# Attention position terms near the diagonal: shifted bf16 products through a scratch instead of fp32 table products

## The chip, the core and the metric

One core of a Trainium2 chip runs the whole program. It has TensorE (matrix products, results in PSUM banks of 512 fp32 columns), VectorE, ScalarE, GpSimd and SyncE, which issues the DMAs; each engine works through its own instructions in order and waits for others at semaphores. DMAs issued by SyncE go into one queue, served by 16 DMA engines. The metric is the device time of one execution in microseconds.

## The reference

A transformer block: layer norm and modulation, an attention with relative position terms, a gated residual, then a block of tree-routed feed-forwards. The change lies in the attention, for 2048 tokens, 16 heads of width 8 and positions clipped to 64 on either side:

```python
rel = jnp.arange(t)[None, :] - jnp.arange(t)[:, None]
rel_pos = jnp.clip(rel + ATT_SPAN, 0, 2 * ATT_SPAN - 1)
p2c_pos = jnp.clip(-rel + ATT_SPAN, 0, 2 * ATT_SPAN - 1)
scores = jnp.einsum('bhqd,bhkd->bhqk', Q, K) * scale
c2p = jnp.einsum('bhqd,shd->bhqs', Q, pos_key) * scale
c2p = jnp.take_along_axis(c2p, rel_pos[None, None, :, :], axis=-1)
p2c = jnp.einsum('bhkd,shd->bhks', K, pos_query) * scale
p2c = jnp.swapaxes(jnp.take_along_axis(p2c, p2c_pos[None, None, :, :], axis=-1), -1, -2)
probs = jax.nn.softmax(scores + c2p + p2c, axis=-1)
```

Far from the diagonal both position terms are constant along a row or a column. Within 64 positions of it every entry takes another of the 128 positions, so the products with the position tables must be shifted by one column from row to row. That part is what the change rewrites.

## The kernel before

The setup (`setup_phase`) makes the projections and writes them to scratches in DRAM: `q_stack`, `k_left_stack` and `k_right_stack` hold, per head, bf16 rows of 2048 tokens in which an fp32 number is split into three bf16 parts (57, 60 and 12 rows, and 48 for the common part); `ext_scratch` holds the fp32 position tables, and `qk_scratch` the fp32 queries and keys.

The attention (`attention_phase`) treats the 16 heads in a pipeline of two passes. In one iteration (`run(ha, pa, hb, pb)`) TensorE does pass a of head `ha`, which finds each row's maximum, and pass b of the head before, `hb`, which makes the scores again, has ScalarE take exponentials (L788) and multiplies by the values (L759). Two of the 17 iterations stand ahead of a loop (`iterations`), whose body holds two, and three behind it. `merged` interleaves both passes in 17 steps. Step 0 has only pass a; each later step has two halves of scores of pass b.

Pass a consists of 84 units, in the order of the list `ORDER`; a place in it is called a position. A unit fills one of three PSUM banks (`ring`), and another engine must empty the bank before the third unit behind it can start. The units are:
- 8 table units, T0 to T7 (L658): the fp32 products of the queries with the shifted table `at_tab`, four each (a profile counts two records for an fp32 product), which ScalarE copies to `at_c2p` (L794).
- 8 window units (L671, L679, L683): fp32 products of keys and table, bf16 products of queries and keys, and turns of `at_c2p`, added up in one bank, which ScalarE copies to `at_win` (L806) and VectorE reduces (L830).
- 4 strip units (L692), which border the window, and 64 far units (L699), which VectorE reduces out of the bank (L833).
The last position turns the row maxima (L704). VectorE splits them in three, and SyncE writes them as rows into the query stack of pass b (L558), where they are subtracted by the product itself. For the window GpSimd subtracts them (L613).

The tables are shifted by the DMA that loads them (`shifted`). Since eight partitions hold one token, each with another shift, GpSimd must clear in the loaded queries and keys (`at_diag`) all that belong to another shift (L591, `mask_classes`).

SyncE's order in one iteration is fixed by its code: with the last head's row turn done, 8 loads of stacks for pass a of the next head (L516, into `qa`, `la`, `ra`) and 8 of this head for pass b (`qb`, `lb`, `rb`); after all table units, `at_tab` and `at_diag` for the next head's queries (L512, L513), and after all window and strip units the same for its keys; then 6 rows of maxima (L558) and 4 stores of the context (L564).

## Time and profile before

| | |
|---|---|
| median of 3 runs | 1956.76 us (1955.02 to 1961.56) |
| the profiled execution | 1960.27 us |
| its span in the profile | 1958.5 us |
| first and last row turn (L704) | 137.8 and 1305.8 us |
| last product of values (L759) starts | 1350.7 us |
| TensorE busy | 1603.8 us, 82% |
| mean TensorE clock granted | 0.908 of full |

The span begins with the setup (to about 66 us), then comes the attention (to about 1352 us), then its output product and the feed-forwards. In the tables of the profile an engine's row gives busy microseconds; the number after "x" counts instructions; what stands in brackets behind a row of a timeline is how long the engine was idle before it and who ended that. A DMA's row on SyncE is the time of its issue only. In the windows, PEclk is the granted clock of TensorE (1.00 is 2.4 GHz, 0.50 is 1.2 GHz), and "DMA share" is the busy share of the 16 DMA engines.

### The profile page before, as it was taken

How to read it: one execution, taken by the hardware profiler on the slowest of the kernel's cores; microseconds unless marked ns; L12 is line 12 of the kernel's file. 1: busy time of each engine (PE TensorE's matmuls, PEld its weight loads, DVE VectorE, ACT ScalarE, POOL GpSimd, SP SyncE). 2: the span in 40 equal slices, each digit the busy share in tenths (PEclk: the TensorE clock that was granted, in tenths of full speed). 3: DMA queues.
4: the chain of work that ended last, by engine and by line, in shares of the span. 5: the costliest groups of instructions: out<-in, count | busy, mean ns of one | idle time of the engine just before them, and what ended most of it. 6: DMA issues, size and time to landing. Idle time of an engine off the chain costs nothing. (4 is left out here: it accounts for less than half of the span.)

```text
span 1958.5 us, 35452 instructions
## 1 busy us (share of the span) xinstructions
PE 1603.8 (82%) x12201; PEld 970.2 (50%) x12201; DVE 1216.2 (62%) x2071; ACT 1105.2 (56%) x2068; POOL 633.0 (32%) x484
## 2 busy tenths in 40 slices
PE   5389999899899898988989989988356666589996
PEld 3255445454454454544544545433145455457886
DVE  6285655555556546556555555542588999838885
ACT  1125555455455545545545555555067788837996
POOL 3244415414244053251440532431223342202111
PEclk9589999899999989999999999988567777789998
DMA  6833413315134133141341431200098898705443
GB/s 162 212 92 77 105 35 88 79 36 113 41 75 100 40 88 66 49 114 29 85 94 36 99 73 41 58 3 26 20 381 350 349 367 361 316 34 191 183 184 142
DMA packets 48354, 244.51 MB, mean 125 GB/s; under 512 B 12210, under 2 KB 20530, under 8 KB 35650
## 3 DMA queue, kind: packets, MB, share of 16 engines
q1 hardware_dynamic: 38978, 103.39, 22.5%
q0 software_dynamic: 9216, 138.94, 18.1%
q8 instruction: 107, 1.75, 0.4%
q14 instruction: 53, 0.43, 0.1%
HBM read 228.73 MB, written 13.17 MB: 124 GB/s over the span
## 5 line engine op out<-in xcount | busy, mean ns | idle before, releaser
L833 DVE TENSOR_REDUCE at_mx<-at_ring 128x1 f32<-128x416 f32 (+1 forms) x987 | 530.6, 588 | 237.2 <-PE at_ring L699 235.7
L788 ACT ACTIVATE at_prob<-at_scores 128x1024 f32<-128x1024 f32 x512 | 513.3, 1024 | 158.8 <-PE at_scores L733 155.5
L591 POOL TENSOR_TENSOR at_diag<-at_diag,at_class 128x2048 f32<-128x2048 f32 x32 | 144.9, 4527 | 738.8 <-DMA at_diag<-qk_scratch 738.8
L613 POOL TENSOR_SCALAR at_win<-at_win,at_mrow 128x384 f32<-128x384 f32 x256 | 313.2, 1249 | 46.9 <-DVE at_mrow L837 46.9
L830 DVE TENSOR_REDUCE at_mx<-at_win 128x7 f32<-128x448 f32 (+1 forms) x192 | 127.0, 665 | 268.7 <-ACT at_win L806 267.5
L1237 ACT ACTIVATE le_q_prod<-le_q_rows,le_q_hid 128x128 f32<-128x128 f32 x768 | 228.5, 389 | 97.8 <-DVE le_q_hid L1210 96.3
L759 PE MATMUL at_ctx<-at_prob,at_vh 128*32 128x512 f32 x2048 | 274.5, 608 | 2.2 <-ACT at_prob L788 0.4
L1301 PE MATMUL le_q_ps<-ident,le_q_prod 128*128 128x128 f32 x768 | 137.5, 354 | 114.3 <-ACT le_q_prod L1237 114.0
L806 ACT COPY at_win<-at_ring 128x512 f32<-128x512 f32 (+1 forms) x185 | 105.1, 568 | 213.8 <-PE at_ring L683 180.5
L658 PE MATMUL at_ring<-at_diag,at_tab 128*128 128x128 f32 x992 | 164.1, 315 | 53.1 <-DMA at_ra<-k_right_stack 30.9
L794 ACT COPY at_c2p<-at_ring 128x512 f32<-128x512 f32 x124 | 72.7, 586 | 214.4 <-PE at_ring L658 214.4
L658 PEld LDWEIGHTS at_ring<-at_diag,at_tab 128*128 128x128 f32 x992 | 137.9, 215 | 102.7 <-issue 72.7
L1301 PEld LDWEIGHTS le_q_ps<-ident,le_q_prod 128*128 128x128 f32 x768 | 122.4, 186 | 130.6 <-ACT le_q_prod L1237 130.1
L699 PE MATMUL at_ring<-at_la,at_qa 57*128 57x416 bf16 (+7 forms) x585 | 154.9, 319 | 19.7 <-ACT at_win L806 10.9
L699 PE MATMUL at_ring<-at_ra,at_qa 57*128 57x416 bf16 (+10 forms) x585 | 163.0, 326 | 9.0 <-ACT at_c2p L794 5.6
L739 PE MATMUL at_scores<-ident,at_win 128*128 128x128 f32 x736 | 144.1, 296 | 7.8 <-POOL at_win L613 7.6
L671 PE MATMUL at_ring<-at_diag,at_tab 128*128 128x128 f32 (+1 forms) x984 | 142.0, 287 | 9.8 <-DVE at_mx L833 2.7
L671 PEld LDWEIGHTS at_ring<-at_diag,at_tab 128*128 128x128 f32 x984 | 119.0, 191 | 56.4 <-DVE at_mx L833 50.5
L733 PE MATMUL at_scores<-at_qb,at_lb 60*128 60x512 bf16 (+3 forms) x512 | 128.6, 355 | 0.0
L733 PE MATMUL at_scores<-at_qb,at_rb 60*128 60x512 bf16 (+3 forms) x512 | 120.9, 346 | 0.0
L1202 DVE TENSOR_TENSOR le_q_prod<-le_q_rows,xf 128x2048 f32<-128x2048 f32 x48 | 109.9, 2289 | 14.4 <-DMA le_q_rows<-in_v_leaves,le_q_index 6.4
L699 PEld LDWEIGHTS at_ring<-at_la,at_qa 57*128 57x128 bf16 x585 | 47.5, 93 | 131.2 <-DVE at_mx L833 63.7
(232 smaller groups left out, 2062.2 us busy)
## 6 DMA issues: line engine op xcount, KB each, us to landing
at_diag<-qk_scratch SPq DMA_DIRECT2D x32, 1024.0 KB, 8.4
at_la<-k_left_stack SPq DMA_DIRECT2D x32, 240.0 KB
at_lb<-k_left_stack SPq DMA_DIRECT2D x32, 240.0 KB
at_qa<-q_stack SPq DMA_DIRECT2D x32, 228.0 KB
at_qb<-q_stack SPq DMA_DIRECT2D x32, 228.0 KB
at_ra<-k_left_stack SPq DMA_DIRECT2D x32, 192.0 KB
at_rb<-k_left_stack SPq DMA_DIRECT2D x32, 192.0 KB
at_tab<-ext_scratch SPq DMA_DIRECT2D x32, 184.0 KB, 4.5
```

Of the source, the lines that this page charges most:

```text
L591: nc.gpsimd.tensor_tensor(v, v, class_mask[:, None, :].to_broadcast([P, T // CL, CL]), ALU.mult).then_inc(tables_ok[w], 1)
L613: nc.gpsimd.tensor_scalar(near, near, mrow[:, pa, i:i + 1], None, ALU.subtract).then_inc(win_less, 1)
L658: last = nc.tensor.matmul(v[:, :, CL * c:CL * (c + 1)], tab[:, 0, col:col + P], toks[:, :, at:at + CL], start=(c == 0), stop=True, skip_gr ...
L671: nc.tensor.matmul(v[:, :, CL * c:CL * (c + 1)], tab[:, 1, col:col + P], strided(diag[:, 1, k0 + CL * c:k0 + CL * (c + 1)], P, end - first ...
L699: last = nc.tensor.matmul(out[:, col:col + width], qa[rows, pa, P * i:P * (i + 1)], (la if is_left else ra)[rows, pa, k:k + width], start= ...
L733: return nc.tensor.matmul(scores[:, half, b, o:o + P * (e - i)], (lb if i > j else rb)[rows, pb, P * j:P * (j + 1)], qb[rows, pb, P * i:P ...
L739: return nc.tensor.matmul(scores[:, half, b, o:o + P], win[:, pb, i, off:off + P], ident[:], is_transpose=True, start=True, stop=True, ski ...
L759: last = nc.tensor.matmul(ctx_ps[32 * g:32 * (g + 1), :], vh[:, pb, j, :], prob[:, (2 * j + half) % 4, b * BANK:(b + 1) * BANK], start=(j ...
L788: nc.scalar.activation(prob[:, n % 4, :], scores[:, n % 2, :, :].rearrange("p b q -> p (b q)"), ACT.Exp, scale=SCALE).then_inc(exped, 1)
L833: nc.vector.reduce_max(mx[:, i, 6 + u:7 + u], bank(ha, pos)[:, 0:far_units(i)[u][0]], AX.X).then_inc(far_max, 1)
L1237: ins = nc.scalar.mul(prod2[:, s, l, :], rows[:, s, W2 + l * D:W2 + (l + 1) * D], hid[:, s, 2, l:l + 1])
L1301: end = nc.tensor.matmul(o, prod2[:, s, l, :], ident[:], is_transpose=True, start=False, stop=(l == LW - 1))
```

## The change

The fp32 table products and the masks go. In their place:

1. The setup writes the position tables as split bf16 rows (`pos_stack`) and no longer the fp32 tables, queries and keys. It writes zeros around the places of a new scratch, `skew_scratch`, that are filled later: 32 small stores.
2. A table unit (n below `N_TAB`) is now four bf16 products of 128 columns, one for each of four tiles of tokens, against the head's position rows (`at_pos`): even ones for the queries, odd ones for the keys. ScalarE copies the bank to one of four slots of `ext` and waits first until the slot's last store has landed (`ext_out`). GpSimd fills the other half of the slot's rows with the last or first value (`tail`). SyncE stores the slot to the scratch with a row pitch of 384 (`write_skew`).
3. `read_skew` reads the rows back with a pitch of 383, which shifts each row by one column: a group of four tiles for `c_win` in one DMA and for `p_win` in two.
4. A window unit consists of the products of queries and keys and of turns of `p_win`. VectorE adds `c_win` to it on the way to `at_win` and then reduces.
5. The order of pass a changes: table units come in pairs at positions 0, 5, 11 and 17, then 20 far units in a row, and the first window units stand at position 39. GpSimd's subtractions for pass b move to the next iteration, between the `tail` copies.
6. SyncE issues the 8 stores and 12 reads of a head behind the stack loads, which become 10 for pass a.

The diff, cut to its core:

```diff
@@ -71,18 +69,17 @@
...
-N_C2P = 8
+N_TAB = 2 * NT // TG
...
-N_NEAR = N_C2P + N_WIN + N_STRIP
-N_KEPT = N_WIN + N_STRIP
+N_NEAR = N_TAB + N_WIN + N_STRIP
...
@@ -167,11 +166,16 @@
...
+            zeros = zer[:].rearrange("p (a e) -> p a e", a=1)
+            for i in range(NT):
+                for w, (a0, a1) in enumerate(((0, P - 1), (2 * P, PITCH))):
+                    store(scratch["skew"][w, i, :, a0:a1].rearrange("(a r) e -> r a e", a=1), zeros[:, :, 0:a1 - a0])
+            for r in range(3):
+                sp.wait_ge(pos_parts, r + 1)
+                for w, order in enumerate((PART_B, PART_A)):
+                    for g in range(len(order)):
+                        if order[g] == r:
+                            store(scratch["pos"][:, g * DK:(g + 1) * DK, w, :], pos_part[:, r, w, :])
...
@@ -417,10 +420,10 @@
...
-        tab = sb("at_tab", [P, 2, TABW])
-        diag = sb("at_diag", [P, 2, T])
-        class_mask = sb("at_class", [P, CL])
-        c2p = sb("at_c2p", [P, 2, NT, P])
+        pos_tab = sb("at_pos", [P, 2, 2, R], BF16)
+        ext = sb("at_ext", [P, SLOTS_T, TG, 2 * P])
+        c_win = sb("at_c_win", [P, NT, WIN])
+        p_win = sb("at_p_win", [P, NT, WIN])
...
@@ -447,16 +453,18 @@
...
-        near = [[n] for n in range(N_C2P + N_WIN)]
...
+        groups = [([0, 1], 3), ([2, 3], 4), ([4, 5], 4), ([6, 7], 20)]
+        first = N_TAB
+        groups += [([first, first + 1], 5), ([first + 2, first + 3], 5)]
+        strip = first + N_WIN
+        groups += [([BLANK, strip, strip + 1], 5), ([first + 4, first + 5], 5), ([first + 6, first + 7], 5),
+                   ([BLANK, strip + 2, strip + 3], 8)]
+        assert sum(few for _, few in groups) == N_FAR
+        ORDER = [n for group, few in groups for n in (*group, *(next(far) for _ in range(few)))] + [N_UNITS]
         UNITS_TO = [sum(n != BLANK for n in ORDER[:pos + 1]) for pos in range(N_A)]
...
-        weight = [0 if n == BLANK else 2 if n < N_C2P else 4 if n < N_C2P + N_WIN else 1 for n in ORDER]
+        weight = [0 if n == BLANK else 2 if N_TAB <= n < N_TAB + N_WIN else 1 for n in ORDER]
...
@@ -507,10 +515,30 @@
...
+            def skewed(w, group, rows, at):
+
+                first, last = rows
+                src = scratch["skew"][w, group * TG:(group + 1) * TG, first:last, :]
+                (tile, _), (row, _), (one, _) = src.ap
+                return bass.AP(src.tensor, src.offset + at, [[row - one, last - first], [tile, TG], [one, WIN]])
+
+            def write_skew(ha, u):
+
+                slot, (group, w) = u % SLOTS_T, divmod(u, 2)
+                lo = P - 1 if w == 0 else 0
+                sp.wait_ge(ext_full, ha * N_TAB + u + 1)
+                sp.dma_start(scratch["skew"][w, group * TG:(group + 1) * TG, :, lo:lo + 2 * P].rearrange("i r e -> r i e"),
+                             ext[:, slot, :, :]).then_inc(ext_out[slot], 16)
+
+            def read_skew(ha, group):
+
+                tiles = slice(group * TG, (group + 1) * TG)
+                for u in (2 * group, 2 * group + 1):
+                    sp.wait_ge(ext_out[u % SLOTS_T], (ha * N_TAB // SLOTS_T + u // SLOTS_T + 1) * 16)
+                sp.dma_start(c_win[:, tiles, :], skewed(0, group, (0, P), P - 1)).then_inc(c_in[group], 16)
+                sp.dma_start(p_win[0:SPAN, tiles, :], skewed(1, group, (0, SPAN), P - 1 - SPAN)
+                             ).then_inc(p_in[group], 16)
+                sp.dma_start(p_win[SPAN:P, tiles, :], skewed(1, group, (SPAN, P), P - 1)).then_inc(p_in[group], 16)
...
@@ -525,13 +553,14 @@
...
+                for base in (0, SPAN):
+                    sp.dma_start(pos_tab[base:base + ROW_QK, p, :, :],
+                                 scratch["pos"][bass.ds(h, 1)].rearrange("a r w s -> (a r) w s")).then_inc(stack_a[p], 16)
...
-            load_tables(0, 0)
             load_stacks_a(0, 0)
-            load_tables(0, 1)
...
@@ -544,13 +573,14 @@
...
                     load_stacks(ha, pa, qb, lb, rb, stack_b)
-                    if not (isinstance(ha, int) and ha == H - 1):
-
-                        sp.wait_ge(c2p_kept, (ha + 1) * N_C2P)
-                        load_tables(ha + 1, 0)
-
-                        sp.wait_ge(win_kept, (ha + 1) * N_KEPT)
-                        load_tables(ha + 1, 1)
+                    if hb is not None:
+
+                        sp.wait_ge(m_turned, ha)
+                    for u in range(N_TAB):
+                        write_skew(ha, u)
+                        if u % 2 and u > 1:
+                            read_skew(ha, u // 2 - 1)
+                    read_skew(ha, NT // TG - 1)
                     sp.wait_ge(m_split, 3 * (ha + 1))
                     for base in (0, SPAN):
...
@@ -579,38 +609,39 @@
...
-            def mask_classes(ha):
-                for w in range(2):
-                    pool.wait_ge(tables_in[w], (ha + 1) * 32)
-                    v = diag[:, w, :].rearrange("p (n t) -> p n t", t=CL)
-                    nc.gpsimd.tensor_tensor(v, v, class_mask[:, None, :].to_broadcast([P, T // CL, CL]), ALU.mult
-                                            ).then_inc(tables_ok[w], 1)
-
...
+            def tail(ha, u):
+
+                slot, at = u % SLOTS_T, (P - 1, P) if u % 2 == 0 else (P, 0)
+                pool.wait_ge(ext_kept, ha * N_TAB + u + 1)
+                pool.sem_inc(tail_asked, 1)
+                nc.gpsimd.tensor_copy(ext[:, slot, :, at[1]:at[1] + P],
+                                      ext[:, slot, :, at[0]:at[0] + 1].to_broadcast([P, TG, P])).then_inc(ext_full, 1)
+
...
+                if hb is not None:
+                    pool.wait_ge(maxed, hb + 1)
+                    pool.sem_inc(less_asked, 1)
+                    for i in range(TURNS[0]):
+                        less(hb, pb, i)
+                if ha is not None:
+                    if not isinstance(ha, int) or ha > 1:
+                        pool.wait_ge(pv, (ha - 1) * NT)
+                    nc.gpsimd.tensor_copy(vh[:, pa, :, 0:DK], keep["v_all"][:, :, bass.ds(ha * DK, DK)]
+                                          ).then_inc(v_ok, 1)
+                for u in range(N_TAB):
+                    if ha is not None:
+                        tail(ha, u)
+                    if hb is not None:
+                        for i in range(TURNS[u], TURNS[u + 1]):
+                            less(hb, pb, i)
             iterations(pool, run)
...
@@ -645,46 +678,34 @@
...
-                    pe.wait_ge(tables_ok[0], ha + 1)
-                    pe.wait_ge(stack_a[pa], loads_of(ha, pa) * 64)
-                if n < N_C2P:
-
...
-                    for c in range(4):
-                        col = KEY0 + P * half - CL * (4 * qh + c)
-                        at = P // 2 * qh + CL * c
-                        last = nc.tensor.matmul(v[:, :, CL * c:CL * (c + 1)], tab[:, 0, col:col + P],
-                                                toks[:, :, at:at + CL], start=(c == 0), stop=True,
-                                                skip_group_check=True)
-                elif n < N_C2P + N_WIN:
...
+                    group, w = divmod(n, 2)
+                    rows = slice(SPAN * (pos % 2), SPAN * (pos % 2) + ROW_QK)
+                    for i in range(TG):
+                        t = group * TG + i
+                        last = nc.tensor.matmul(out[:, i * R:(i + 1) * R], (la if w else qa)[rows, pa, P * t:P * (t + 1)],
+                                                pos_tab[rows, pa, w, :], start=True, stop=True, skip_group_check=True)
...
+                    for group in range(max(first * 4 // NT - (q == 0), 0), min((end + (q == 3) + TG - 1) // TG, NT // TG)):
+                        pe.wait_ge(p_in[group], (ha + 1) * 32)
...
-                    for c in range(4):
-                        col = QRY0 - CL * (4 * q + c)
-                        nc.tensor.matmul(v[:, :, CL * c:CL * (c + 1)], tab[:, 1, col:col + P],
-                                         strided(diag[:, 1, k0 + CL * c:k0 + CL * (c + 1)], P, end - first),
-                                         start=(c == 0), stop=False, skip_group_check=True)
...
+                    keys = slice(SPAN * (1 - q % 2), SPAN * (2 - q % 2))
+                    rows = slice(keys.start, keys.start + ROW_M)
...
-                                         start=False, stop=False, skip_group_check=True)
+                                         start=(i == first), stop=False, skip_group_check=True)
...
-                        last = nc.tensor.matmul(v[:, i - first, :], c2p[keys, q // 2, i, :], ident[keys, keys],
+                        j, c = i + (-1, 0, 0, 1)[q], P if q < 2 else 0
+                        last = nc.tensor.matmul(v[:, i - first, :], p_win[keys, j, c:c + P], ident[keys, keys],
...
@@ -787,25 +807,27 @@
...
+                        slot, at = n % SLOTS_T, 0 if n % 2 == 0 else P
+                        if n >= SLOTS_T or not (isinstance(ha, int) and ha == 0):
+
+                            act.wait_ge(ext_out[slot], (ha * N_TAB // SLOTS_T + n // SLOTS_T) * 16)
+                        nc.scalar.copy(ext[:, slot, :, at:at + P], bank(ha, pos).rearrange("p (i s) -> p i s", s=R)
+                                       ).then_inc(ext_kept, 1)
+                    elif N_TAB + N_WIN <= n < N_NEAR:
...
@@ -820,14 +842,28 @@
...
+                            if n < N_TAB + N_WIN:
+                                for group in range(first // TG, (end + TG - 1) // TG):
...
+                                banked = bank(ha, pos)[:, 0:SPAN * (end - first)].rearrange("p (i k) -> p i k", k=SPAN)
+                                nc.vector.tensor_tensor(kept, banked, c_win[:, first:end, SPAN * q:SPAN * (q + 1)], ALU.add
+                                                        ).then_inc(near_kept, 1)
+                                dve.wait_ge(near_kept, ha * N_WIN + n - N_TAB + 1)
...
```

SyncE in the first iteration with both passes. Before, from the last stack loads of pass b (`at_qb`, `at_lb`, `at_rb`) to the rows of maxima:

```order
L516 DMA at_qb<-q_stack 57x2048
L516 DMA at_lb<-k_left_stack 60x2048
L516 DMA at_rb<-k_left_stack 48x2048
L516 DMA at_rb<-k_right_stack 12x2048
L512 DMA at_tab<-ext_scratch 128x1x368 [waits c2p_kept]
L513 DMA at_diag<-qk_scratch 128x1x2048
L512 DMA at_tab<-ext_scratch 128x1x368 [waits win_kept]
L513 DMA at_diag<-qk_scratch 128x1x2048
L558 DMA at_qb<-at_mpart 1x16x128 [waits m_split]
```

The same place of the changed kernel (L544 are the stack loads, L530 the stores of the slots of `ext`, L538 to L541 the reads):

```order
L544 DMA at_qb<-q_stack 57x2048
L544 DMA at_lb<-k_left_stack 60x2048
L544 DMA at_rb<-k_left_stack 48x2048
L544 DMA at_rb<-k_right_stack 12x2048
L530 DMA skew_scratch<-at_ext 128x4x256 [waits ext_full,m_turned]
L530 DMA skew_scratch<-at_ext 128x4x256 [waits ext_full] x3
L538 DMA at_c_win<-skew_scratch 128x4x256 [waits ext_out1,ext_out0]
L539 DMA at_p_win<-skew_scratch 64x4x256
L541 DMA at_p_win<-skew_scratch 64x4x256
L530 DMA skew_scratch<-at_ext 128x4x256 [waits ext_full] x2
L538 DMA at_c_win<-skew_scratch 128x4x256 [waits ext_out3,ext_out2]
```

Where two pairs of loads for the next head stood, stores and reads of this head stand.

ScalarE at the beginning of the loop's body. Before, the first five table copies and the first exponentials:

```order
L794 COPY at_c2p<-at_ring 128x8x64 [waits unit]
L792 REGISTER_ALU
L794 COPY at_c2p<-at_ring 128x8x64 [waits unit]
L784 ISA
L787 REGISTER_ALU [waits score]
L788 ACTIVATE at_prob<-at_scores 128x1024 [waits pv]
L784 REGISTER_ALU
L788 ACTIVATE at_prob<-at_scores 128x1024 [waits pv,score]
```

The same place of the changed kernel, from the copy of T3 on (L817 are the table copies, L808 the exponentials):

```order
L817 COPY at_ext<-at_ring 128x4x128 [waits ext_out3,unit]
L812 REGISTER_ALU
L816 ISA [waits unit]
L817 COPY at_ext<-at_ring 128x4x128 [waits ext_out0]
L812 REGISTER_ALU
L817 COPY at_ext<-at_ring 128x4x128 [waits ext_out1,unit]
L804 ISA
L807 REGISTER_ALU [waits score]
L808 ACTIVATE at_prob<-at_scores 128x1024 [waits pv]
```

The copies of T4 and T5 stand together ahead of the first exponential, and each has a second wait, for a DMA (`ext_out0`, `ext_out1`).

TensorE at the beginning of that iteration, behind the row turn of the head before. Before:

```order
L704 MATMUL at_ring<-ident,at_mrow 16x128
L658 MATMUL at_ring<-at_diag,at_tab 128x8x16 x4
L699 MATMUL at_ring<-at_ra,at_qa 128x448
L658 MATMUL at_ring<-at_diag,at_tab 128x8x16 x4
```

Of the changed kernel:

```order
L688 MATMUL at_ring<-at_pos,at_qa 128x128 x4
L688 MATMUL at_ring<-at_pos,at_la 128x128 x4
L759 MATMUL at_scores<-ident,at_win 128x128 x2
L753 MATMUL at_scores<-at_qb,at_lb 128x256
L753 MATMUL at_scores<-at_qb,at_lb 128x512
L720 MATMUL at_ring<-at_ra,at_qa 128x416
```

The first two rows are T4 and T5; behind them comes the first half of scores of pass b, then a far unit.

## Rows read from the trace of the kernel before

**Rows 1.** The page's first part: busy us, share and instructions of each engine.

```profile
PE 1603.8 (82%) x12201; PEld 970.2 (50%) x12201; DVE 1216.2 (62%) x2071; ACT 1105.2 (56%) x2068; POOL 633.0 (32%) x484
```

**Rows 2.** Windows: busy us of each engine, granted clock, DMA share, GB/s.

```profile
700.00:800.00 100.00, 93.47 (x815) 50.30 (x810) 58.11 (x109) 59.29 (x73) 39.03 (x29) 1.00 0.35 80
...
688.00:692.00 4.00, 4.00 (x17) 3.31 (x16) 0.62 (x1) 0.59 (x1) 4.00 (x3) 0.50 0.18 34
```

**Rows 3.** The view of line L704: ns of one, first and last start.

```profile
L704 PE MATMUL at_ring<-ident,at_mrow x16: 269/269/372, 137.8 to 1305.8; 128*16 128x128 f32 x16
```

**Rows 4.** Timeline of TensorE: start us, us, line, operation, count, idle before.

```profile
606.25 0.27 PE L704 MATMUL at_ring<-ident,at_mrow 128*16 128x128 f32 x1 [1.47 <-DVE at_mrow L837]
...
609.23 1.16 PE L658 MATMUL at_ring<-at_diag,at_tab 128*128 128x128 f32 x8
...
617.70 0.22 PE L699 MATMUL at_ring<-at_la,at_qa 57*128 57x128 bf16 x1
617.76 0.28 PE L699 MATMUL at_ring<-at_ra,at_qa 57*128 57x288 bf16 x1
...
639.96 1.16 PE L671 MATMUL at_ring<-at_diag,at_tab 128*128 128x128 f32 x8
641.05 0.40 PE L679 MATMUL at_ring<-at_la,at_qa 48*128 48x64 bf16 x8
...
681.28 0.27 PE L704 MATMUL at_ring<-ident,at_mrow 128*16 128x128 f32 x1 [1.47 <-DVE at_mrow L837]
...
687.66 2.07 PE L658 MATMUL at_ring<-at_diag,at_tab 128*128 128x128 f32 x8 [3.33 <-issue]
...
763.46 0.27 PE L704 MATMUL at_ring<-ident,at_mrow 128*16 128x128 f32 x1 [1.47 <-DVE at_mrow L837]
```

**Rows 5.** Timeline of ScalarE: the first two exponentials of a head.

```profile
617.98 1.94 ACT L788 ACTIVATE at_prob<-at_scores 128x1024 f32<-128x1024 f32 x2 [0.17 <-PE at_scores L733]
```

**Rows 6.** Groups by line, 137 to 1350 us: count, busy, mean ns, idle before.

```profile
L833 DVE TENSOR_REDUCE at_mx<-at_ring 128x1 f32<-128x416 f32 (+1 forms) x961 | 516.5, 588 | 208.7 <-PE at_ring L699 207.3
```

**Rows 7.** Timeline of SyncE: start us, us of issue, the DMA.

```profile
27.97 0.41 SPq L157 DMA_DIRECT2D ext_scratch<-su_ext  x1
37.00 0.39 SPq L157 DMA_DIRECT2D qk_scratch<-su_qkT  x1
...
602.22 0.54 SPq L512 DMA_DIRECT2D at_tab<-ext_scratch  x1
...
614.53 0.27 SPq L516 DMA_DIRECT2D at_qa<-q_stack  x1
...
620.39 3.73 SPq L516 DMA_DIRECT2D at_lb<-k_left_stack  x1
...
625.12 0.97 SPq L516 DMA_DIRECT2D at_rb<-k_right_stack  x1
...
629.23 0.58 SPq L513 DMA_DIRECT2D at_diag<-qk_scratch  x1
```

**Rows 8.** Timeline of GpSimd: its masks, idle before, and what ended that.

```profile
120.59 4.52 POOL L591 TENSOR_TENSOR at_diag<-at_diag,at_class 128x2048 f32<-128x2048 f32 x1 [9.83 <-DMA at_diag<-qk_scratch]
...
610.08 4.52 POOL L591 TENSOR_TENSOR at_diag<-at_diag,at_class 128x2048 f32<-128x2048 f32 x1 [39.10 <-DMA at_diag<-qk_scratch]
...
645.78 4.54 POOL L591 TENSOR_TENSOR at_diag<-at_diag,at_class 128x2048 f32<-128x2048 f32 x1 [11.39 <-DMA at_diag<-qk_scratch]
```

**Rows 9.** Windows of 5 us behind the stack loads; the last two columns are DMA.

```profile
630.00:635.00 5.00, 5.00 (x49) 2.21 (x49) 2.73 (x6) 3.03 (x4) 4.39 (x5) 1.00 1.04 233
...
640.00:645.00 5.00, 4.87 (x49) 3.04 (x49) 2.72 (x6) 3.25 (x4) 0.00 (x0) 1.00 0.19 77
```

**Rows 10.** The page's sixth part: DMAs, KB each, median us to landing.

```profile
at_qb<-at_mpart SPq DMA_DIRECT2D x96, 4.0 KB, 2.2
...
ext_scratch<-su_ext SPq DMA_DIRECT2D x1, 383.0 KB, 3.0
```

152 lines of the change are left out of this document (58 added, 94 removed).

## The prediction

> **What bounds the kernel now.** I read the page's busy table first: TensorE is the fullest engine, 82% of the span, VectorE has 62%, ScalarE 56%, GpSimd 32% [rows 1]. A stretch of 100 us inside the attention sharpens that: TensorE 93.5 us, VectorE 58.1, ScalarE 59.3, GpSimd 39.0 [rows 2]. Then I took the one product that closes a head's first pass, the turn of the row maxima (L704): 16 of them from 137.8 to 1305.8 us, 77.9 us a head [rows 3]. Three in a row stand at 606.25, 681.28 and 763.46: a head takes 75.0 us, and 82.2 when the loop's body starts anew. The surplus of 7.2 is a gap of 3.33 us and then half clock: eight records of a table unit take 2.07 us after the gap and 1.16 before it, at a granted clock of 0.50 [rows 2, 4]. So inside a head TensorE sets the pace. Last I read SyncE's queue, because the change puts most of its new work there.
>
> **What TensorE saves.** The fp32 part of a window unit (L671) holds TensorE from 639.96 to 641.05, 1.09 us, and a table unit (L658) is the same eight records. The L671 parts go: 8 x 1.09 = 8.7 us a head. A new table unit is four bf16 products of 128 columns; the nearest row is a 128-column bf16 product of L699, behind which the next starts 0.06 us later, so about 0.25 us a unit: 8 x 0.84 = 6.7 us [rows 4]. The products of queries and keys and the 62 turns stay. Together 15.4 us a head.
>
> **What the others pay.** VectorE gets 8 additions of up to 512 columns. No such row exists; the bounds are the reduction of 416 columns at 588 ns and the 0.97 us of a 1024-column activation, and I take 0.6, so 4.8 us [rows 5, 6]. It was busy 58% of 78 us, 45 us a head, and stays near 50. ScalarE loses eight copies. GpSimd loses two masks of 4.5 us a head and gets eight copies of 128x512: at the mask's rate (2048 columns in 4.52 us) 1.1 us each, at twice that 2.3, so 9 to 18 us for 9 [rows 8]; it was busy 39%. None of these binds. If nothing waited, a head would take 75.0 - 15.4 = 59.6 us.
>
> **What now waits: ScalarE, for a store.** SyncE issues, in order: the rows of maxima, the context, 18 stack loads (20 after the change), and only then the first store of `ext`. ScalarE's copy of the fifth table unit (T4) reuses slot 0, so it waits until that store has landed. T4 is the twelfth place of the head, and behind its copy on ScalarE stand the copy of T5 and every exponential. TensorE can get one half of scores and two units further. No such wait exists in the kernel before, but its price can be read. In the head that follows 606.25 the stacks are issued from 614.53 to 626.1 us, one of them blocked for up to 3.7 us by a full queue. The table pair (at_tab, at_diag) whose second DMA is issued behind them at 629.23 was there only at 645.78, where GpSimd stopped waiting for it; the pair with nothing in front, issued from 602.22, was there at 610.08 [rows 7, 8]. So the queue works on the stacks until about 641 us, long after their issue. The windows say why: the DMA share is 1.04, and from 640 to 645 it is 0.19, which is three engines of sixteen, at 77 GB/s [rows 9]. The query stack has 57 rows, 4 KB each, and three engines carry far more of them than the rest.
>
> The Trainium skill, "DMA: Bandwidth & Descriptors", section "Why a DMA increments its semaphore by 16 and not by 1", says that a DMA issued from SyncE runs on the largest number of engines up to 16 that divides its outer dimensions, and on the lowest-numbered ones: 3 for 57 rows, and 16, those three among them, for a store of 128 rows. The trace agrees with the three (0.19 is 3/16).
>
> The new store takes the place of the pair. The pair is 1.2 MB and cost, alone, 7.9 us less the 2.2 that even 4 KB need, so 5.7; or, with 3/16 of its bytes at the 77 GB/s of three engines, 3.0. I take 4.4. The store is 0.5 MB: by the store of 383 KB that lands in 3.0 us it costs 1.1 us, by the pair 2.4; I take 1.7 [rows 7 to 10]. It lands at 645.8 - 4.4 + 1.7 = 643.1, 36.9 us after the head's L704 (bounds 35.0 to 39.0). T5 needs the second store, 1.9 us later, and its copy takes 0.6: the first exponential starts 39.4 us after L704. Before, it started at 617.98, 11.7 us after [rows 5].
>
> **The rest of a head.** From that exponential to the next L704 it was 681.28 - 617.98 = 63.3 us. Of it go three table units, T5 to T7 (3.3), come two cheap ones (0.5), and go the L671 parts (8.7): 51.8. TensorE has then been idle for nearly 30 us, so I add what a restart cost at the loop's turn, 7.2 - 3.3 = 3.9 us. Period 39.4 + 51.8 + 3.9 = 95.1 us; the loop's own gap now lies inside the wait. The reads of shifted rows (1 MB a group) queue behind the stores. At 1.7 us for each 0.5 MB the second group lands about 55 us after L704, and the first window unit, in step 6 of 17, wants it at about 57: worth 0. At 2.4 it is some 5 us late.
>
> **The sum**, against the profiled execution of 1960.3 us (span 1958.5):
> Heads 1 to 15: before, 1305.8 - 137.8 = 1168 us. After, 14 heads of 95.1, and the last with half of the stacks, whose store lands some 13 us earlier, 82: 1413. +245.
> Head 0: GpSimd got its third table pair at 120.59, behind three sets of stacks and two more pairs. Without three pairs and with the store, 120.6 - 3 x 4.4 + 1.7 = 109; copy of T5 done at 111; VectorE still has 53 reductions, 12 over windows and 8 additions, 73 x 0.54 (516.5 us / 961) = 39 us; 3 for reads. L704 at 153 against 137.8: +15 [rows 3, 6, 8].
> Setup: 44 small stores more at 0.41 us of issue are 18 us on SyncE, which stood idle from 28.4 to 37.0 and a little before, and a store of 2 MB goes [rows 7]. I take +3 (0 to 8).
> 1960.3 + 245 + 15 + 3 = 2223. The runs' median is 3.5 us below the profiled one: **2220 us**.
> Low: store at 35.0, restart 2, rest 50: 89.5 a head, 84 us less in 15, and the setup at 0: 2130; to 2110 for copies and rows of maxima that SyncE gets out a little earlier. High: reads 5 us late in each head, +75: 2300.
>
> **Rivals.**
> *The saving arrives* (the other side). If the first store is not held up behind the stacks, a head takes 59.6 us, 66.8 at the loop's turn, 63.2 on average against 77.9: 15 x 14.7 = 220 less, 1735 us. For it: TensorE is the bound and loses a fifth of its work. Against it: one queue served in order, and 16 us of waiting behind the same stacks. It decides at the landing of the first store: at 36.9 - (95.1 - 77.9) = 20 us after L704 wait and saving cancel. Chance 0.09.
> *The queue drains evenly.* If only bytes counted, 2.9 MB at the 233 GB/s of the best window are 12.4 us; the store lands 8.3 + 12.4 + 2 = 23 us after L704 and a head takes 81 us, or 77 if the short wait costs no clock: 1950 to 2030 us. Against it: the share of 0.19 [rows 9]. Chance 0.05.
> The same page's "Specifications" gives a core 358 GB/s of HBM; by it the stacks would be 8 us, a head under 77 and the time about 1930, an estimate. The trace agrees badly: 233 GB/s in the best window of that load.
> *Stores and reads pile up too.* The chain as forecast, and the window units wait 10 us and more for their groups in each head: over 2300. Chance 0.06.
> The forecast has 0.80. Faster by over 0.3%, which is about what this measurement can tell from no change, 0.10; within it 0.02; slower 0.88.
>
> **What would show it.** ScalarE waiting before the copies of T4 and T5 for a DMA, 25 to 30 us a head, and not before T0 to T3. The row turn every 95 us, without the alternation of 75 and 82. Half clock after each wait. A table unit at a quarter of a microsecond. Wrong would be: ScalarE waiting for TensorE as now, the row turn every 60 to 67 us, or the wait moved to the window units.

## The result, and the profile after the change

| | before | after |
|---|---|---|
| median, us | 1961.12 (5 runs) | 2236.65 (5 runs, 2222.86 to 2239.99) |
| ratio, 95% interval | | 1.1397 [1.1356, 1.1438] |
| profiled execution, span, us | 1960.3, 1958.5 | 2222.86, 2221.1 |

The changed kernel is 14% slower: 276 us by the medians, 17 us above the 2220 of the prediction and inside its range. The profiled execution, against which the sum was made, took 2222.9 us where the sum gave 2223. Part of that agreement is luck, as the last sections show. Now and then one execution of a kernel is slower than its others, at a lower granted clock; the ratios leave such runs out, while the medians of 1910.1 and 1834.7 us below each include one.

The page of the kernel after: rows of its first and second parts (busy us; slices of the span in tenths, the last row in GB/s), two groups of its fifth (busy us, mean ns, then idle time before and what ended it) and a row of its sixth (KB each, median us to landing):

```profile
PE 1451.3 (65%) x10665; PEld 748.9 (34%) x10665; DVE 1307.0 (59%) x2200; ACT 1030.6 (46%) x1940; POOL 555.3 (25%) x577
...
PEclk8556885869678696877869678697976778779998
DMA  6748263552825437263452825446016889953544
GB/s 142 202 121 201 48 165 85 123 148 64 204 54 155 122 87 190 49 175 88 121 150 61 205 53 155 110 98 180 3 35 259 333 347 369 369 201 121 198 167 161
...
L817 ACT COPY at_ext<-at_ring 128x512 f32<-128x512 f32 x122 | 67.6, 588 | 521.6 <-DMA skew_scratch<-at_ext 430.9
...
L625 POOL COPY at_ext<-at_ext 128x512 f32<-128x512 f32 x128 | 76.3, 611 | 415.3 <-ACT at_ext L817 415.3
...
skew_scratch<-at_ext SPq DMA_DIRECT2D x128, 512.0 KB, 10.4
```

TensorE has fallen from 82% [rows 1] to 65% of the span: no engine is a bound any more. The row of L817 names what took its place. ScalarE's copies of table units cost 67.6 us of work and 521.6 of waiting, 430.9 of it for stores of `ext`: 27 us for each of 16 heads. The line that turns the row maxima, here L725 (ns of one, first and last start):

```profile
L725 PE MATMUL at_ring<-ident,at_mrow x16: 269/269/373, 162.1 to 1576.2; 128*16 128x128 f32 x16
```

That is 94.3 us a head against 77.9 [rows 3]: (1576.2 - 162.1) / 15. The turns at 924.25 and 1019.31 stand 95.1 us apart, and the alternation of 75 and 82 is gone: it lies in the wait. The timelines of ScalarE, of TensorE and of SyncE in that head (start, us, line, operation, idle before in brackets):

```profile
927.78 1.07 ACT L817 COPY at_ext<-at_ring 128x512 f32<-128x512 f32 x2 [1.60 <-PE at_ring L688]
929.42 1.09 ACT L817 COPY at_ext<-at_ring 128x512 f32<-128x512 f32 x2 [0.57 <-PE at_ring L688]
960.54 0.58 ACT L817 COPY at_ext<-at_ring 128x512 f32<-128x512 f32 x1 [30.03 <-DMA skew_scratch<-at_ext]
961.88 0.58 ACT L817 COPY at_ext<-at_ring 128x512 f32<-128x512 f32 x1 [0.76 <-DMA skew_scratch<-at_ext]
962.36 2.17 ACT L808 ACTIVATE at_prob<-at_scores 128x1024 f32<-128x1024 f32 x2
```

```profile
928.99 0.39 PE L688 MATMUL at_ring<-at_pos,at_qa 48*128 48x128 bf16 x4
929.50 0.39 PE L688 MATMUL at_ring<-at_pos,at_la 48*128 48x128 bf16 x4
930.03 0.90 PE L720 MATMUL at_ring<-at_ra,at_qa 57*128 57x448 bf16 x3
...
934.44 0.55 PE L720 MATMUL at_ring<-at_ra,at_qa 57*128 57x416 bf16 x1
...
961.18 0.29 PE L720 MATMUL at_ring<-at_la,at_qa 57*128 57x128 bf16 x1 [26.19 <-ACT at_ext L817]
```

```profile
932.74 0.27 SPq L544 DMA_DIRECT2D at_qa<-q_stack  x1
...
944.62 0.33 SPq L544 DMA_DIRECT2D at_rb<-k_right_stack  x1
945.09 11.97 SPq L530 DMA_DIRECT2D skew_scratch<-at_ext  x4
961.87 0.37 SPq L538 DMA_DIRECT2D at_c_win<-skew_scratch  x1
```

T0 to T3 are copied at once. The copy of T4 waits 30.03 us and starts 36.3 us after the row turn; ahead of the store of T0, which frees its slot, SyncE has issued 18 loads of stacks and position rows, from 932.74 to 944.95. TensorE goes on with other products until 935.0, then stands still for 26.19. The windows of that wait (busy us of the engines, granted clock, DMA share, GB/s) show where the time goes:

```profile
938.00:942.00 4.00, 0.00 (x0) 0.00 (x0) 0.00 (x0) 0.00 (x0) 0.00 (x0) 0.50 1.01 202
...
949.00:952.00 3.00, 0.00 (x0) 0.00 (x0) 0.00 (x0) 0.00 (x0) 0.00 (x0) 0.50 0.22 85
...
954.00:956.00 2.00, 0.00 (x0) 0.00 (x0) 0.00 (x0) 0.00 (x0) 0.00 (x0) 0.50 0.20 80
957.00:959.00 2.00, 0.00 (x0) 0.00 (x0) 0.00 (x0) 0.00 (x0) 0.00 (x0) 0.50 1.02 348
```

No engine works, and for whole microseconds the DMA share is 0.20 to 0.22 at 80 to 85 GB/s, the three engines of [rows 9]. The reading is that a store which can run at 348 GB/s waits for its parts on those three; the split below tests it.

### The profile page after: what moved, and what is told of

Same layout as the page of the kernel before. It is cut to its first block and busy times, and to the rows that moved or that the text cites. A ratio compares the mean times of both kernels' runs of the same rounds, so it can differ in the third digit from the quotient of the medians.

```text
span 2221.1 us, 33423 instructions
## 1 busy us (share of the span) xinstructions
PE 1451.3 (65%) x10665; PEld 748.9 (34%) x10665; DVE 1307.0 (59%) x2200; ACT 1030.6 (46%) x1940; POOL 555.3 (25%) x577
## 5 line engine op out<-in xcount | busy, mean ns | idle before, releaser
L808 ACT ACTIVATE at_prob<-at_scores 128x1024 f32<-128x1024 f32 x512 | 514.6, 1023 | 346.9 <-PE at_scores L753 343.5
L720 PE MATMUL at_ring<-at_la,at_qa 57*128 57x416 bf16 (+7 forms) x592 | 176.3, 338 | 397.0 <-ACT at_ext L817 368.0
L817 ACT COPY at_ext<-at_ring 128x512 f32<-128x512 f32 x122 | 67.6, 588 | 521.6 <-DMA skew_scratch<-at_ext 430.9
L779 PE MATMUL at_ctx<-at_prob,at_vh 128*32 128x512 f32 x2048 | 298.3, 658 | 2.1 <-ACT at_prob L808 0.4
L720 PE MATMUL at_ring<-at_ra,at_qa 57*128 57x416 bf16 (+10 forms) x591 | 183.8, 375 | 36.8 <-ACT at_ext L817 20.4
L625 POOL COPY at_ext<-at_ext 128x512 f32<-128x512 f32 x128 | 76.3, 611 | 415.3 <-ACT at_ext L817 415.3
L861 DVE TENSOR_TENSOR at_win<-at_ring,at_c_win 128x512 f32<-128x512 f32 (+1 forms) x120 | 80.5, 671 | 64.1 <-PE at_ring L704 63.6
L1224 DVE TENSOR_REDUCE le_q_hid<-le_q_prod 128x16 f32<-128x2048 f32 x48 | 109.7, 2286 | 1.6
L759 PEld LDWEIGHTS at_scores<-ident,at_win 128*128 128x128 f32 x736 | 82.7, 150 | 76.2 <-issue 54.9
L720 PEld LDWEIGHTS at_ring<-at_ra,at_qa 57*128 57x128 bf16 x591 | 49.0, 100 | 132.5 <-DVE at_mx L869 52.7
L1580 ACT ACTIVATE mi_prod<-mi_rows,mi_hid 128x128 f32<-128x128 f32 x256 | 78.2, 390 | 0.5
```

The costliest lines, as they stand in the source:

```text
L720: last = nc.tensor.matmul(out[:, col:col + width], qa[rows, pa, P * i:P * (i + 1)], (la if is_left else ra)[rows, pa, k:k + width], start= ...
L759: return nc.tensor.matmul(scores[:, half, b, o:o + P], win[:, pb, i, off:off + P], ident[:], is_transpose=True, start=True, stop=True, ski ...
L779: last = nc.tensor.matmul(ctx_ps[32 * g:32 * (g + 1), :], vh[:, pb, j, :], prob[:, (2 * j + half) % 4, b * BANK:(b + 1) * BANK], start=(j ...
L808: nc.scalar.activation(prob[:, n % 4, :], scores[:, n % 2, :, :].rearrange("p b q -> p (b q)"), ACT.Exp, scale=SCALE).then_inc(exped, 1)
L1224: nc.vector.tensor_reduce(hid[:, s, 0, :], prod1[:], AX.X, ALU.add).then_inc(reduced, 1)
```

## The experiments

A head is the mean distance of the row turns, (last - first) / 15. Each kernel is compared with the kernel before on its own chip.

| kernel | median, us | ratio to before | head, us |
|---|---|---|---|
| before | 1961 | 1 | 77.9 |
| after | 2236.7 | 1.140 [1.136, 1.144] | 94.3 |
| split loads | 2120.7 | 1.079 [1.071, 1.086] | 87.8 |
| eight slots | 2233.0 | 1.139 [1.132, 1.145] | 94.6 |
| order | 1902.9 | 0.971 [0.965, 0.977] | 73.5 |
| order, split | 1910.1 | 0.970 [0.963, 0.977] | |
| order, slots | 1926.1 | 0.980 [0.973, 0.986] | 75.6 |
| order, split, slots | 1902.3 | 0.973 [0.969, 0.977] | 73.4 |
| order, late windows | 1858.7 | 0.948 [0.942, 0.953] | 70.7 |
| order, split, late windows | 1850.9 | 0.944 [0.941, 0.947] | 70.6 |
| order, split, slots, late windows | 1834.7 | 0.933 [0.926, 0.941] | 69.3 |
| no trip through the scratch | 1812.3 | 0.924 [0.921, 0.927] | 67.9 |
| no trip, more products | 1853.5 | 0.944 [0.938, 0.950] | 71.1 |
| before, split loads | 1962.4 | 1.001 [0.998, 1.003] | |

The heads are those of one profiled execution each. The "slots" kernels have eight slots of `ext` where the change has four, "split" ones load the stacks in parts of 48 rows and the rest.

### Is it the place in SyncE's queue?

Stores and reads of shifted rows go ahead of the stack loads; not a byte more or less is moved.

```diff
             def run(ha, pa, hb, pb):
-                if ha is not None and not (isinstance(ha, int) and ha == H - 1):
-                    ...
-                    load_stacks_a(ha + 1, 1 - pa)
                 if ha is not None:
-                    ...
-                    load_stacks(ha, pa, qb, lb, rb, stack_b)
                     ...
                     read_skew(ha, NT // TG - 1)
+                    if not (isinstance(ha, int) and ha == H - 1):
+                        load_stacks_a(ha + 1, 1 - pa)
+                    if not isinstance(ha, int) or ha > 1:
+                        sp.wait_ge(pv, (ha - 1) * NT)
+                    load_stacks(ha, pa, qb, lb, rb, stack_b)
```

> SyncE issues the 8 stores and 12 reads of the shifted rows first and the 18 stack loads and 2 loads of position rows behind them; nothing else differs from the changed kernel (2236.7 us, a head 95 us). Theory Q (the first store waits behind the stacks): ScalarE's wait ahead of T4 shrinks from 30 us to under 5 us, a head takes 63 to 70 us, the kernel 1760 to 1860 us, faster than the kernel before. Theory R (the round trip of 8 MB through the scratch is itself too slow, wherever it stands): the wait moves to the window units, a head stays at 85 us or more, the kernel above 2080 us.

It took 1902.9 us: 334 less than after the change, and 59 less than before it. The direction is as expected, the size is not: 1760 to 1860 us and 63 to 70 us a head were, and a head took 73.5. The timeline of ScalarE, in the head whose row turn is at 737.62:

```profile
749.39 0.58 ACT L814 COPY at_ext<-at_ring 128x512 f32<-128x512 f32 x1 [5.50 <-DMA skew_scratch<-at_ext]
750.64 0.58 ACT L814 COPY at_ext<-at_ring 128x512 f32<-128x512 f32 x1 [0.66 <-PE at_ring L717]
751.12 2.17 ACT L805 ACTIVATE at_prob<-at_scores 128x1024 f32<-128x1024 f32 x2
```

The wait of 30.03 us is 5.50, and the first exponential starts 13.5 us after the turn instead of 38.1. So the place in the queue is shown to be the cause of the loss: moving it gave back the 276 us and more. The rest of the head, to the next turn at 809.44, took 58.3 us; the 51.8 of the forecast were too few here too. That is taken up below.

### Is it the bytes ahead, or how they are spread?

The order stays that of the change. Of the 18 loads (the expectations count two more) four have 57 rows and four 60; they are made as 48 and 9, and 48 and 12. The bytes are the same.

```diff
-                    load_rows(q[base:base + ROW_M, p, :], "qst", h, ROW_M, done[p])
-                    load_rows(l[base:base + ROWS, p, :], "klst", h, ROWS, done[p])
+                    load_part(q, p, base, "qst", h, 0, ROW_QK, done)
+                    load_part(q, p, base, "qst", h, ROW_QK, ROW_M, done)
+                    load_part(l, p, base, "klst", h, 0, ROW_QK, done)
+                    load_part(l, p, base, "klst", h, ROW_QK, ROWS, done)
```

> Order of the changed kernel, but each stack load of 57 or 60 rows is issued as one of 48 rows and one of 9 or 12, so that the same bytes spread over more DMA engines (26 issues and 2 for position rows instead of 18 and 2). Theory Q with three overloaded engines: the first store lands 7 to 10 us earlier, about 28 us after the row turn, a head takes 85 to 88 us, the kernel 2090 to 2140 us. If bytes or the number of issues decide and not the three engines: no change or a little slower, 2230 to 2270 us.

It took 2120.7 us, inside the range of the first theory and 116 less than after, though SyncE issues eight DMAs more a head. Windows of 5 us in the wait of one head, and one row of the waits from 400 to 1200 us (total, times, longest):

```profile
875.00:880.00 5.00, 0.00 (x0) 0.00 (x0) 0.00 (x0) 0.00 (x0) 0.00 (x0) 0.50 1.05 183
880.00:885.00 5.00, 0.00 (x0) 0.00 (x0) 0.00 (x0) 0.00 (x0) 0.00 (x0) 0.50 1.04 222
```

```profile
ACT at_ext L823 <- DMA skew_scratch<-at_ext: 186.9, 13, 22.8
```

The stretches at 0.2 are gone: all engines work through the wait, and it has shrunk from some 30 us to at most 22.8. The imbalance was worth 94.3 - 87.8 = 6.5 us a head. Most of what is left of the wait went with the order. The split took both kinds of rows at once; which of the two mattered is told by the trace alone (0.2 is three engines of sixteen), not by this run.

The kernel before with the same split is the control.

> The kernel before, with only its stack loads split over more engines. Theory Q: nothing on the path waits for the stacks or the table pair there, GpSimd's mask only gets its data some 7 to 10 us earlier; 1950 to 1970 us, no change. If the three busy engines slow something on the path in that kernel too, it would be faster by 1% or more.

It took 1962.4 us, ratio 1.0007 [0.9984, 1.0031]. The same three engines were behind in the kernel before too [rows 9], and nothing on its path waited for them.

### Is it the number of slots?

```diff
+SLOTS_E = 8
...
-        ext = sb("at_ext", [P, SLOTS_T, TG, 2 * P])
+        ext = sb("at_ext", [P, SLOTS_E, TG, 2 * P])
...
-                        if n >= SLOTS_T or not (isinstance(ha, int) and ha == 0):
-                            act.wait_ge(ext_out[slot], (ha * N_TAB // SLOTS_T + n // SLOTS_T) * 16)
+                        if not (isinstance(ha, int) and ha == 0):
+                            act.wait_ge(ext_out[n % SLOTS_T], (ha * N_TAB // SLOTS_T) * 16)
```

> The changed kernel with eight slots of ext instead of four, so that no table copy waits for a store of its own head; SyncE's order as in the changed kernel. Theory Q: the stores and reads still stand behind the stacks, so ScalarE's wait ahead of T4 goes, and the wait comes back at the first window units, whose rows are read about 52 us after the row turn; a head 85 to 93 us, the kernel 2080 to 2210 us. If the shortage of slots alone is the cause: a head of 60 to 67 us, 1730 to 1830 us.

It took 2233.0 us, the same as four slots and above the 2080 to 2210 that I expected; where the wait went is as expected. Waits from 400 to 1200 us (total, times, longest):

```profile
PE at_ring L700 <- DMA at_p_win<-skew_scratch: 212.9, 10, 24.9
...
DVE at_win L862 <- PE at_ring L705: 264.8, 36, 26.1
```

ScalarE no longer waits; the window units now wait up to 24.9 us a head for the shifted rows. A buffer was not what was short. The work was late, and its next consumer met it.

### What is left of the wait, once the order is right?

> Both edits: shifted rows first, and the stacks behind them split over more engines. Theory Q: 0 to 5 us a head better than the new order alone, 60 to 66 us a head, 1730 to 1800 us; the split is worth less here, because stacks that come late are only wanted by the next head. Theory R: above 2080 us.

> Shifted rows first, eight slots, and the stack loads split over more engines. The split gave nothing beside the new order (1910 against 1903 us). Expected within 1% of the kernel with the new order and eight slots; clearly faster only if late stacks or rows of maxima delay the first half of scores.

> Shifted rows first, and eight slots of ext. With the new order alone (1902.9 us) ScalarE still waits 5.5 us ahead of T4 and 0.7 ahead of T5. If that wait costs its length: 5 to 7 us a head, 1800 to 1840 us. If the reads are what comes next (the window units wait for their groups): 0 to 3 us a head, 1860 to 1900 us.

Beside the order, neither the split (1910.1), nor eight slots (1926.1), nor both (1902.3) brought anything that shows: the intervals of all four ratios overlap. Of the first I had expected 1730 to 1800 us, and of the second at most 1900 by either theory. The clock is mixed into this comparison: in the profiled executions it was 0.831 with the order alone and 0.809 with the slots, so what the slots do there is not separated from it. The waits of the kernel with order and slots, from 400 to 1100 us, show who had inherited the lateness:

```profile
PE at_ring L697 <- DMA at_p_win<-skew_scratch: 28.1, 18, 2.7
```

The window units wait for the shifted rows twice a head. So they were moved, the first to position 46 instead of 39.

```diff
-        groups = [([0, 1], 3), ([2, 3], 4), ([4, 5], 4), ([6, 7], 20)]
+        groups = [([0, 1], 3), ([2, 3], 4), ([4, 5], 4), ([6, 7], 27)]
         first = N_TAB
-        groups += [([first, first + 1], 5), ([first + 2, first + 3], 5)]
+        groups += [([first, first + 1], 4), ([first + 2, first + 3], 4)]
         strip = first + N_WIN
-        groups += [([BLANK, strip, strip + 1], 5), ([first + 4, first + 5], 5), ([first + 6, first + 7], 5),
-                   ([BLANK, strip + 2, strip + 3], 8)]
+        groups += [([BLANK, strip, strip + 1], 4), ([first + 4, first + 5], 4), ([first + 6, first + 7], 4),
+                   ([BLANK, strip + 2, strip + 3], 6)]
```

> Shifted rows first with four slots, and the late window units. Same reasoning against 1902.9 us: 1860 to 1890 us if the window units' waits cost time, 1895 to 1915 us if not.

> Shifted rows first, eight slots, split stacks, and the first window units at position 46 instead of 39 (27 far units instead of 20 behind T7, fewer later). If waits for the reads are what is left above the 1812 us without a round trip: 1840 to 1885 us. If it is the clock and the contention of the transfers: 1890 to 1915 us, no change from 1902.

> Shifted rows first on SyncE, split stack loads and late window units, with four slots of ext as after the change. It is the best version less its eight slots, so it says whether its 24 us over the version with order and late windows alone come from the slots or from the split. Theory S (slots): ScalarE's copy of T4 waits 5.5 us for the first store wherever there are four slots; with the reads of shifted rows no longer wanted early this wait is what is left, 15 heads of 1.5 to 2 us: 1850 to 1870 us. Theory P (split): with the order changed, slots alone gave nothing (1926 against 1903 us), and what delays the later loads and the next head's stacks is the imbalance: 1825 to 1845 us. I think S likelier, as with the early windows the split beside the order gave nothing either (1910 against 1903).

Order and late windows took 1858.7 us, with the split 1850.9, with the eight slots too **1834.7**, 6.7% below the kernel before; the first and the last came out 1 and 5 us below the ranges expected. Only now did the slots seem to count: a head takes 70.6 us without and 69.3 with them, 19 us in 15, and 16 us by the medians. The split gave nothing a head (70.7 and 70.6), and its 8 us are within the two intervals, which overlap; those with and without the slots just touch. That is what theory S says, and 1850.9 lies in its range. Which wait the later windows took away is not settled to the last: they brought 73.5 - 70.7 = 2.8 us a head, of which the trace with the order alone shows 1.1 as waits of TensorE for the reads (10.2 us in 9 heads).

### What does the trip through the scratch cost, and what does the new form save?

Here nothing is stored to or read from the scratch, and the window units add zeros: the near-diagonal position terms are missing from the output. All products, copies and additions stay.

```diff
-                    for u in range(N_TAB):
-                        write_skew(ha, u)
-                        if u % 2 and u > 1:
-                            read_skew(ha, u // 2 - 1)
-                    read_skew(ha, NT // TG - 1)
...
-                            act.wait_ge(ext_out[slot], (ha * N_TAB // SLOTS_T + n // SLOTS_T) * 16)
+                            act.wait_ge(ext_full, ha * N_TAB + n - SLOTS_T + 1)
```

> The changed kernel without the stores to the scratch and without the reads: the copies of shifted rows stay at zero, so the position terms near the diagonal are left out of the result. Every product, copy, addition and reduction of the changed kernel is still made, and the stack loads stand where they stood. It measures what the new form costs on the engines alone. Theory P (the prediction's price: TensorE sets the pace and gives back all of 15.4 us): a head of 60 to 64 us, 1730 to 1790 us. Theory V (the three banks and VectorE's longer work take part of it back; with the shifted rows first a head still took 73.5 us): 66 to 72 us a head, 1800 to 1880 us.

It took 1812.3 us, 67.9 us a head. That lies in the range of theory V. So even with no store and no read of shifted rows the new form saves 10.0 us a head, not 15.4. The windows of 700 us, first of the kernel before, then of this one:

```profile
400.00:1100.00 700.00, 634.25 (x5337) 340.83 (x5336) 394.90 (x744) 384.94 (x466) 254.13 (x166) 0.98 0.31 70
```

```profile
400.00:1100.00 700.00, 628.23 (x5087) 247.04 (x5086) 505.42 (x932) 391.58 (x450) 251.58 (x261) 0.88 0.20 45
```

TensorE's work fell from 634.25 / 700 x 77.9 = 70.6 us a head to 60.9, and it is as full as before (91% and 90%), but its mean granted clock fell from 0.98 to 0.88. Theory V put the loss down to the banks and to VectorE's longer work; that would show as idle time of TensorE, of which there is hardly more than before. Behind nearly every row turn a stretch of 7 to 14 us passes at half clock, where the kernel before has one behind every other turn only. Here behind the turn at 678.35:

```profile
680.00:684.00 4.00, 2.99 (x31) 1.05 (x27) 3.36 (x6) 1.79 (x4) 4.00 (x5) 1.00 0.02 3
684.00:688.00 4.00, 3.65 (x20) 1.84 (x21) 2.13 (x5) 1.69 (x4) 4.00 (x6) 0.63 0.15 28
688.00:692.00 4.00, 4.00 (x23) 1.92 (x20) 2.08 (x4) 3.19 (x5) 4.00 (x6) 0.50 0.76 154
692.00:696.00 4.00, 4.00 (x21) 0.81 (x18) 2.04 (x4) 1.89 (x2) 4.00 (x4) 0.59 1.03 208
```

Ten microseconds at half clock are at most 5 us of work lost, about what the saving lacks. My theory was that the head's start had become too thin for TensorE, short table products between far units: it is busy 2.99 of 4 us just before the clock falls. If so, more products there should hold the clock and pay for themselves. The kernel makes the products of T0 to T3 four times, with the trip left out as above:

```diff
-                    for i in range(TG):
+                    for i in [*range(TG)] * (4 if n < 4 else 1):
```

> The kernel without the round trip (1812.3 us; position terms near the diagonal left out), in which the table units T0 to T3 make each product four times with the same result: 48 more products of 128 columns a head, some 3 us of TensorE in step 0, where its granted clock fell to 0.50 for about 10 us in every head. Theory C (the sparse start of a head costs the clock): the clock stays at 1.00 in the heads that don't begin the loop's body, and the added work costs less than its length, 0 to 1 us a head, 1795 to 1830 us. If the clock falls for another reason: it stays at 0.50 there and the added work costs 2 to 4 us a head, 1840 to 1875 us.

It took 1853.5 us, 41 more, and a head 71.1 us. The clock was at half all the same, here behind the turn at 719.98:

```profile
716.00:720.00 4.00, 3.01 (x21) 0.84 (x19) 2.95 (x6) 2.81 (x3) 0.00 (x0) 1.00 0.00 0
720.00:724.00 4.00, 3.87 (x44) 1.74 (x45) 2.83 (x6) 1.29 (x2) 3.87 (x4) 1.00 0.01 1
724.00:728.00 4.00, 3.59 (x51) 2.64 (x47) 2.00 (x4) 2.09 (x4) 4.00 (x6) 0.84 0.05 9
728.00:732.00 4.00, 3.66 (x20) 1.80 (x20) 2.24 (x5) 2.02 (x4) 3.75 (x6) 0.50 0.37 73
...
406.00:452.00 46.00, 43.93 (x259) 17.97 (x257) 22.76 (x44) 19.67 (x24) 20.55 (x22) 0.52 0.27 51
```

The start is filled now, 3.87 and 3.59 of 4 us where it was 2.99, and the clock falls behind it. So this theory fell. That the last 4 us ahead of the turn stay thin, 3.01 busy, doesn't tell it either: the kernel before is thinner there, and its clock holds behind the turn at 606.25.

```profile
602.00:606.00 4.00, 2.67 (x18) 0.77 (x18) 3.56 (x8) 3.03 (x4) 0.00 (x0) 1.00 0.68 166
606.00:610.00 4.00, 3.63 (x28) 1.48 (x28) 1.89 (x7) 1.02 (x1) 0.00 (x0) 1.00 0.69 149
610.00:614.00 4.00, 4.00 (x28) 3.04 (x27) 1.94 (x4) 1.76 (x3) 3.92 (x1) 1.00 0.08 14
```

What the added work costs by itself is not shown. The 3.2 us a head are about its length, but the clock over 400 to 1100 us is lower too, 0.85 against 0.88. Part of that lies in long stretches: this trace has two stretches of some 46 us at half clock (one is the last row of the first view, with TensorE 96% busy), and the trace with no trip has one, from 866 to 912 us. One such stretch costs up to 22 us, or 1.5 us a head. That the clock is lower is shown, why it is stays open.

## Why the prediction was right, and where it was not

| step | predicted | in the profile after |
|---|---|---|
| T4's copy after the row turn | 36.9 (35.0 to 39.0) | 36.3 |
| first exponential after it | 39.4 | 38.1 |
| from there to the next turn | 51.8 + 3.9 = 55.7 | 57.0 |
| period | 95.1, last 82 | 95.1, last 81.1; mean 94.3 |
| row turn of head 0 | 153 (+3 setup) | 162.1 |
| addition on VectorE, ns | 600 (588 to 970) | 671 |
| copy on GpSimd, ns | 1100 to 2300 | 611 |

(An addition is L861, `80.5, 671` of busy us and mean ns in the groups by line.)

**The wait.** That ScalarE's copy of T4 waits for the first store, and that this store comes behind the stacks and their three slow engines, was the core of the forecast. It is confirmed by the trace and by two edits, one for each part of it: 334 us with the order, 116 with the split. The landing, built from the pair that the store replaces, came out 0.6 us too late for a wait of 30. The count of loads ahead was wrong by two, 16 before and 18 after and not 18 and 20; no term of the sum uses it.

**The engines a load gets.** With the 57 rows made as 48 and 9 the stretches at 0.2 were gone, and 116 us. The Trainium skill, "DMA: Bandwidth & Descriptors", section "Why a DMA increments its semaphore by 16 and not by 1", says that the engines a DMA gets are the largest number up to 16 that divides its outer dimensions; the runs agree. The rival *the queue drains evenly* could thus be made true by an edit, and was mis-sized: priced at 77 to 81 us a head, it gave 87.8. It counted 233 GB/s for 2.9 MB; with all engines at work the windows of the wait show 183 and 222, and SyncE issues eight DMAs more. The store reaches 348 GB/s, the stack loads 183 to 233 in these windows, and two slices of the feed-forwards show 369. The Trainium skill, "DMA: Bandwidth & Descriptors", section "Specifications", gives a limit of some 358 GB/s of HBM for a core; the store comes near it, and the 369 lies above it.

**TensorE's saving was mis-sized.** The term "together 15.4 us a head" is too large: 10.0 us arrive when nothing waits for the trip. The busy time fell by 9.7 us a head while the clock fell too; if all of 60.9 us scaled with the clock, 0.98 instead of 0.88 would make it 6 us less. That is an estimate, and an upper one. Another part is the table unit, "a quarter of a microsecond" in the forecast: T2 starts at 928.99, T3 at 929.50 and the next unit at 930.03, so each takes some 0.5 us. Only T0 and T1, whose products overlap in the trace, took 0.23 us together, from 927.23 to 927.46. Six units at 0.5 and a pair at 0.23 are 3.2 us where the sum had 2.0. The two together cover the missing 5.4; how it divides between them is not shown. In the forecast the error hardly showed, because 3.9 us were added for half clock after the wait: 57.0 us came for 55.7. The windows from 964 to 968 us are indeed at 0.50 and from 968 to 972 at 0.96:

```profile
964.00:968.00 4.00, 4.00 (x22) 1.26 (x19) 1.26 (x3) 3.44 (x5) 4.00 (x5) 0.50 1.11 264
968.00:972.00 4.00, 3.85 (x30) 1.32 (x27) 2.90 (x6) 1.94 (x2) 4.00 (x5) 0.96 1.10 317
```

In the rival it would have shown. "The saving arrives" was priced at 1735 us; with no trip at all it is 1812, and with the store first in the queue 1903. The rival's mechanism is right, and the kernel on the other side of it is real, but the forecast would have given it 168 us too much.

**The setup was mis-sized.** "+3 (0 to 8)" was up to +7.5 on SyncE: the attention's first load, one of stacks, went out at 73.68 us. Before, the table pair went out first, at 66.14, and the stacks from 67.83 on. The row turn of head 0 came at 162.1, 6 us later than 153 + 3. Its timeline on SyncE:

```profile
23.50 15.62 SPq L156 DMA_DIRECT2D skew_scratch<-su_zer  x32
39.16 8.52 SPq L156 DMA_DIRECT2D pos_stack<-su_pos_part  x12
47.73 2.78 SPq L156 DMA_DIRECT2D q_stack<-su_part  x3
73.68 0.27 SPq L544 DMA_DIRECT2D at_qa<-q_stack  x1
```

The 44 small stores took 24.1 us, 0.55 each and not 0.41. They pushed the stores of the stacks 10 us back, from 37.43 to 47.73.

**GpSimd's copy was bounded wrongly.** 611 ns lie below both of the ends, which came from a mask of two inputs. It cost the forecast nothing, since GpSimd is 25% busy.

**Reads "worth 0".** Right for the change as made, over the attention from 162 to 1576 us:

```profile
L699 PE MATMUL at_ring<-at_la,at_qa 57*128 57x64 bf16 x930 | 47.5, 191 | 2.5 <-DVE at_mx L869 1.7 <-DMA at_p_win<-skew_scratch 0.3
```

But it held only because the wait for the store came first: with eight slots the reads cost the same 25 us, and with the order mended 1 to 3 us a head.

**What came out by luck.** Against the profiled execution the sum missed by less than 1 us, but its terms did not. The heads gave 1 us more than forecast and the setup and head 0 another 6. What stands behind the last row turn, where the sum changed nothing, took 652.7 us before and 644.9 after, 8 us less; in the order kernel it is 651 and without the trip 657, with the same code there. The median, moreover, lies 14 us above that execution. The range covers all of it.

From these steps the cost of the trip can be read as a ladder of heads: 94.3 after the change, 73.5 with the order, 70.7 with late windows, 69.3 with split and slots, 67.9 with no trip. So some 1.4 us a head of the trip seem to be left in the best version, which is no more than one long stretch at half clock makes. (Late windows were not tried without the trip.)

## What to carry to other kernels

A change that trades engine work for a trip through memory is decided by where its first DMA stands in the queue: ask what is issued ahead of it, how many bytes that is and over how many engines they spread, and which instruction cannot go on until it lands. Here the same edit is 14% slower behind 18 bulk loads and 3% faster ahead of them, and 5% faster once the consumers come later too (6.7% with split loads and eight slots). An imbalance that costs nothing (ratio 1.0007) may be worth 116 us as soon as something on the path queues behind it; and when a wait moves to another place at the same length, as with eight slots, it is lateness and no shortage of buffers.

## What the runs showed of the hardware that I had not expected

- Eight loads of 57 and 60 rows among 18 in a queue cost 6.5 us a head over the same bytes in parts of 48 rows and the rest; in the stretches at a DMA share of 0.20 to 0.22 the DMA moved 80 to 85 GB/s, and 348 with all engines at work on a store.
- The granted clock of TensorE can fall to 0.50 for about 10 us with the engine 91% busy or more in the same windows (3.65 and 4.00 of 4 us), behind a window of 2.99, and also behind windows of 3.87 and 3.59 when 3 us more of bf16 products stand there. It can stay there for 46 us at 43.93 us busy.
- GpSimd copies 128x512 fp32 in 611 ns where the source is one column repeated, about half of what its masks need for each element; VectorE adds a window from PSUM and SBUF in 671 ns for 512 columns.
